# A transformer block on eight cores: w_qkv laid out as six pieces, q and k apart from v, and a new order of calls

**Trace summary.** The page is one execution under the profiler, slowest core; times in us unless marked ns, Lnnn a source line. Parts: engine busy times, 40 slices in busy tenths (PEclk is TensorE's granted clock), DMA queues, the critical chain, the costliest instruction groups (busy, mean ns, idle before and its releaser), DMA issues.

```text
span 49.5 us, 1216 instructions; the slowest of 8 cores (48.7 to 49.5 us)
## 1 busy us (share of the span) xinstructions
PE 43.7 (88%) x384; PEld 38.1 (77%) x384; DVE 35.5 (72%) x148; ACT 30.7 (62%) x101; POOL 26.5 (53%) x42
## 2 busy tenths in 40 slices
PE   0899999596999999999999999999999999999500
PEld 0899894284858998687999898989888896999300
DVE  0053967379999999999497997988984744856620
ACT  3600550727994979799999999999089107171000
POOL 4705330140499956297807987660999994040400
PEclk9999999999999999999999999999999999999998
DMA  0494799999300000000000000000000000000101
GB/s 0 112 205 98 163 293 316 285 336 337 136 2 0 0 0 13 7 0 7 0 0 0 0 13 0 0 0 0 0 0 0 13 0 0 0 0 0 53 1 52
DMA packets 1573, 3.02 MB, mean 61 GB/s; under 512 B 160, under 2 KB 1056, under 8 KB 1568
## 3 DMA queue, kind: packets, MB, share of 16 engines
q1 hardware_dynamic: 1568, 2.96, 20.6%
HBM read 2.83 MB, written 0.13 MB: 60 GB/s over the span
## 4 chain that ended last, share of the span: by engine, by line
PE 69%; DMA 14%; DVE 4%; SPq 3%; issue 3%; ACT 3%; DVEq 0%
DMA w_sb<-w_qkv 14%; PE bank L770 12%; PE bank L785 12%; PE bank L759 10%; PE bank L806 8%; PE bank L836 4%; PE bank L846 4%; PE bank L830 4%; PE bank L745 3%; PE bank L736 2%; PE bank L737 2%; PE bank L738 2%; PE bank L746 2%; PE bank L747 2%; SPq L226 2%
## 5 line engine op out<-in xcount | busy, mean ns | idle before, releaser
L273 POOL TENSOR_TENSOR probs<-probs,inv_total 128x512 f32<-128x512 f32 (+1 forms) x16 | 13.6, 865 | 9.2 <-DVE inv_total L520 9.1
L368 ACT ACTIVATE probs<-probs,neg_max 128x256 f32<-128x256 f32 (+1 forms) x32 | 14.3, 453 | 1.5 <-DVE neg_max L513 1.5
L513 DVE CUSTOM_DVE_ANT_0 probs<-bank,mask 128x256 f32<-128x256 f32 (+1 forms) x32 | 9.8, 348 | 0.7 <-PE bank L759 0.6
L770 PE MATMUL bank<-ident,probs 128*128 128x128 f32 x48 | 7.5, 279 | 0.0
L759 PE MATMUL bank<-qk 64*128 64x256 f32 (+1 forms) x64 | 6.6, 340 | 0.2 <-DVE qk L504 0.2
L770 PEld LDWEIGHTS bank<-ident,probs 128*128 128x128 f32 x48 | 5.4, 141 | 1.3 <-issue 0.5
L368 ACT ACTIVATION_READ_ACCUMULATOR probs<-probs,neg_max 128x1 f32 x32 | 6.3, 196 | 0.0
L785 PE MATMUL bank<-probsT,v_sb 128*64 128x128 f32 x96 | 6.1, 277 | 0.0
L852 PE MATMUL bank<-ident 128*128 128x128 f32 x24 | 4.7, 370 | 1.4 <-POOL ident L240 1.4
L340 ACT ACTIVATE w_hi<-w_sb 128x128 fp32r<-128x128 f32 (+2 forms) x8 | 2.9, 407 | 4.9 <-DMA w_sb<-w_qkv 4.9
L759 PEld LDWEIGHTS bank<-qk 64*128 64x128 f32 x64 | 4.6, 186 | 1.6 <-DVE qk L504 0.6
(11 more groups left out here) (92 smaller groups left out, 81.3 us busy)
## 6 DMA issues: line engine op xcount, KB each, us to landing
w_sb<-w_qkv SPq DMA_DIRECT2D x1, 768.0 KB, 8.4
wo_sb<-w_out SPq DMA_DIRECT2D x1, 512.0 KB, 9.4
wf_sb<-w_ffn SPq DMA_DIRECT2D x1, 512.0 KB, 10.2
w_sb<-w_qkv SPq DMA_DIRECT2D x2, 192.0 KB, 4.0
w_sb<-w_qkv SPq DMA_DIRECT2D x1, 384.0 KB, 6.7
x_sb<-x SPq DMA_DIRECT2D x1, 128.0 KB, 2.1
out<-y SPq DMA_DIRECT2D x2, 64.0 KB, 1.7
col_sb<-columns SPq DMA_DIRECT2D x1, 71.0 KB, 9.4
```

The costliest lines, as they stand in the source:

```text
L273: nc.gpsimd.tensor_tensor(p_, p_, inv_total[:, s].unsqueeze(2).to_broadcast([P, 2, keys(s)]), ALU.mult).then_inc(probs_ready, 1)
L368: nc.scalar.activation(p_, p_, ACT.Exp, bias=neg_max[:, s, h:h + 1], scale=-1.0, accum_out=total[:, s, h:h + 1]).then_inc(exp_done, 1)
L513: nc.vector.tensor_tensor_reduce(out=probs[:, s, h, 0:k], in0=ps_score[s][h], in1=mask[:, 2 * P - k:], scale=1.0, scalar=MASKED, op0=ALU.a ...
L770: last = nc.tensor.transpose(ps_T[c][:, o:o + P], probs[:, s, h, kt * P:(kt + 1) * P], ident[:])
```

**Starting point.**

| what | value |
|---|---|
| time, median of 3 runs | 51.6 us (51.52 to 51.61) |
| profiled execution, its own time | 51.56 us |
| its span (slowest core; the others from 48.7) | 49.5 us |
| PE busy | 43.7 us (88%), 384 matmuls |
| DVE busy | 35.5 us (72%) |
| ACT busy | 30.7 us (62%) |
| POOL busy | 26.5 us (53%) |
| DMA queue of the loads | 1568 packets, 2.96 MB |

**Reference program.**

```python
# x: (8, 256, 128); w_qkv: (128, 16, 192); w_out: (16, 64, 128); hidden 512; all float32
h = layernorm(x)
q, k, v = split(einsum('bse,ehd->bshd', h, w_qkv), 3, axis=-1)      # 16 heads of 64
logits = einsum('bqhd,bkhd->bhqk', q, k) / sqrt(64)                 # causal mask
x = x + einsum('bshd,hde->bse', softmax(logits) @ v, w_out)
h = layer_norm(layernorm(x), ln1_g, ln1_b)
h = gelu(h @ ternary_quant(w1).T + b1)
x = x + layer_norm(h, ln2_g, ln2_b) @ ternary_quant(w2).T + b2
```

**Modification.** The host lays out each of the 128 rows of w_qkv as q, k of pair 0; of pair 1; of pairs 2 and 3; v of pairs 0 to 3; q, k of pairs 4 to 7; v of pairs 4 to 7. Each of these is one DMA, six in place of four. V's weights have tiles of their own (wv_sb, wv_hi, wv_lo). The lists of calls of GpSimd, ScalarE, VectorE and TensorE are reordered.

```diff
@@ -63,9 +63,12 @@
         xn = sb("xn", [P, QT, E])
         xT_hi = sb("xT_hi", [P, S], F32R)
         xT_lo = sb("xT_lo", [P, S], F32R)
-        w_sb = sb("w_sb", [P, PAIRS, 3, PD])
-        w_hi = sb("w_hi", [P, PAIRS, 3, PD], F32R)
-        w_lo = sb("w_lo", [P, PAIRS, 3, PD], F32R)
+        w_sb = sb("w_sb", [P, PAIRS, 2, PD])
+        w_hi = sb("w_hi", [P, PAIRS, 2, PD], F32R)
+        w_lo = sb("w_lo", [P, PAIRS, 2, PD], F32R)
+        wv_sb = sb("wv_sb", [P, PAIRS, PD])
+        wv_hi = sb("wv_hi", [P, PAIRS, PD], F32R)
+        wv_lo = sb("wv_lo", [P, PAIRS, PD], F32R)
         wo_sb = sb("wo_sb", [P, PAIRS, E])
         qk = sb("qk", [P, PAIRS, 2, S])
         v_sb = sb("v_sb", [P, QT, PAIRS, PD])
@@ -147,6 +150,7 @@
 
         x_loaded = sem("x_loaded")
         w_loaded = [sem(f"w_loaded{n}") for n in range(len(W_PIECES))]
+        wv_loaded = [sem(f"wv_loaded{n}") for n in range(2)]
         wo_loaded = sem("wo_loaded")
         ffn_loaded = sem("ffn_loaded")
         columns_loaded = sem("columns_loaded")
@@ -222,8 +226,17 @@
         @block.sync
         def _(sp):
             sp.dma_start(x_sb[:], x_tiles).then_inc(x_loaded, 16)
+            place = 0
             for n, (a, z) in enumerate(W_PIECES):
-                sp.dma_start(w_sb[:, a:z], w_qkv[:, a:z]).then_inc(w_loaded[n], 16)
+                size = 2 * (z - a) * PD
+                sp.dma_start(w_sb[:, a:z].rearrange("p n c d -> p (n c d)"),
+                             w_rows[:, place:place + size]).then_inc(w_loaded[n], 16)
+                place += size
+                if n >= 2:
+                    size = HALF * PD
+                    sp.dma_start(wv_sb[:, (n - 2) * HALF:(n - 1) * HALF].rearrange("p n d -> p (n d)"),
+                                 w_rows[:, place:place + size]).then_inc(wv_loaded[n - 2], 16)
+                    place += size
             sp.dma_start(wo_sb[:], w_out).then_inc(wo_loaded, 16)
             sp.dma_start(wf_sb[:], w_ffn).then_inc(ffn_loaded, 16)
             sp.dma_start(col_sb[:], columns).then_inc(columns_loaded, 16)
@@ -263,7 +276,7 @@
                 a, z = half * HALF, (half + 1) * HALF
                 pool.wait_ge(v_w_hi, half + 1)
                 pool.wait_ge(v_w_lo, half)
-                nc.gpsimd.tensor_tensor(w_lo[:, a:z, 2], w_sb[:, a:z, 2], w_hi[:, a:z, 2].bitcast(F32),
+                nc.gpsimd.tensor_tensor(wv_lo[:, a:z], wv_sb[:, a:z], wv_hi[:, a:z].bitcast(F32),
                                         ALU.subtract).then_inc(v_w_lo, 1)
 
             def normalise(s):
@@ -304,8 +317,8 @@
             k_low(0)
             k_low(1)
             k_low(2)
+            k_low(3)
             normalise(0)
-            k_low(3)
             normalise(1)
             v_low(1)
             normalise(2)
@@ -318,13 +331,13 @@
             normalise(9)
             normalise(10)
             normalise(11)
+            w2_scale(0)
             normalise(12)
             normalise(13)
             normalise(14)
             normalise(15)
-            w2_scale(0)
+            w2_scale(1)
             ln2_power(0)
-            w2_scale(1)
             w2_halve()
             w2_add()
             ln2_power(1)
@@ -342,8 +355,8 @@
 
             def v_high(half):
                 a, z = half * HALF, (half + 1) * HALF
-                act.wait_ge(w_loaded[half + 2], 16)
-                nc.scalar.copy(w_hi[:, a:z, 2], w_sb[:, a:z, 2]).then_inc(v_w_hi, 1)
+                act.wait_ge(wv_loaded[half], 16)
+                nc.scalar.copy(wv_hi[:, a:z], wv_sb[:, a:z]).then_inc(v_w_hi, 1)
 
             def q_first():
 
@@ -394,53 +407,53 @@
             w_high(0, 1)
             w_high(1, 0)
             w_high(1, 1)
+            w_high(2, 0)
             q_first()
-            w_high(2, 0)
             w_high(2, 1)
             v_high(0)
+            w_high(3, 0)
             exponential(0, 0)
-            exponential(0, 1)
-            w_high(3, 0)
             w_high(3, 1)
             v_high(1)
+            exponential(0, 1)
             exponential(1, 0)
             exponential(1, 1)
-            probsT_copy(0)
             weight_sum(0)
+            weight_sum(1)
             exponential(2, 0)
+            exponential(2, 1)
             probsT_copy(1)
-            exponential(2, 1)
-            weight_sum(1)
             exponential(3, 0)
             exponential(3, 1)
+            probsT_copy(0)
             exponential(4, 0)
             exponential(4, 1)
             exponential(5, 0)
             exponential(5, 1)
             exponential(6, 0)
             probsT_copy(2)
-            probsT_copy(3)
             exponential(6, 1)
             exponential(7, 0)
+            probsT_copy(3)
             exponential(7, 1)
             exponential(8, 0)
+            probsT_copy(4)
             exponential(8, 1)
             exponential(9, 0)
+            probsT_copy(5)
             exponential(9, 1)
-            probsT_copy(5)
-            probsT_copy(4)
             exponential(10, 0)
             exponential(10, 1)
             exponential(11, 0)
             probsT_copy(6)
+            probsT_copy(7)
             exponential(11, 1)
             exponential(12, 0)
             exponential(12, 1)
-            probsT_copy(7)
             exponential(13, 0)
             exponential(13, 1)
+            probsT_copy(8)
             exponential(14, 0)
-            probsT_copy(8)
             exponential(14, 1)
             exponential(15, 0)
             probsT_copy(9)
@@ -534,7 +547,7 @@
 
                 a, z = half * HALF, (half + 1) * HALF
                 dve.wait_ge(v_w_hi, half + 1)
-                nc.vector.tensor_tensor(w_lo[:, a:z, 2], w_sb[:, a:z, 2], w_hi[:, a:z, 2].bitcast(F32),
+                nc.vector.tensor_tensor(wv_lo[:, a:z], wv_sb[:, a:z], wv_hi[:, a:z].bitcast(F32),
                                         ALU.subtract).then_inc(v_w_lo, 1)
 
             def weight_means():
@@ -629,71 +642,71 @@
                 nc.vector.scalar_tensor_tensor(out=y[:, f], in0=centred[:, f], scalar=r3[:, f:f + 1],
                                                in1=x_bias[:, f], op0=ALU.mult, op1=ALU.add).then_inc(y_ready, 1)
 
+            xT_high(0)
             q_low(0)
-            xT_high(0)
             xT_high(1)
             xT_low(0)
             xT_low(1)
             q_low(1)
             k_first()
+            q_low(2)
             qk_copy(1)
-            q_low(2)
             v_low(0)
+            qk_copy(2)
             mask_and_max(0)
-            qk_copy(2)
             qk_copy(3)
-            invert(0)
-            mask_and_max(1)
             q_low(3)
             v_copy(0)
+            invert(0)
+            v_copy(1)
+            mask_and_max(1)
+            qk_copy(4)
             invert(1)
-            v_copy(1)
+            qk_copy(5)
             mask_and_max(2)
-            qk_copy(4)
-            qk_copy(5)
+            qk_copy(6)
             mask_and_max(3)
+            qk_copy(7)
             invert(2)
-            qk_copy(6)
-            qk_copy(7)
             mask_and_max(4)
             invert(3)
             mask_and_max(5)
             invert(4)
             mask_and_max(6)
+            invert(5)
             mask_and_max(7)
-            invert(5)
+            v_copy(2)
+            invert(6)
             v_copy(3)
             mask_and_max(8)
-            v_copy(2)
             mask_and_max(9)
-            invert(6)
+            mask_and_max(10)
             invert(7)
+            mask_and_max(11)
+            mask_and_max(12)
+            invert(8)
+            out_copies(0, 4)
             weight_means()
-            invert(8)
-            mask_and_max(10)
-            mask_and_max(11)
             invert(9)
+            weight_gains()
+            mask_and_max(13)
             weight_scales()
-            mask_and_max(12)
-            out_copies(0, 4)
-            mask_and_max(13)
+            ternary_minus(1)
             invert(10)
             invert(11)
+            ternary_plus(1)
+            invert(12)
+            out_copies(4, 4)
+            invert(13)
             mask_and_max(14)
-            ternary_minus(0)
-            invert(12)
-            ternary_minus(1)
             mask_and_max(15)
-            invert(13)
-            out_copies(4, 4)
-            ternary_plus(0)
-            weight_gains()
             invert(14)
-            invert(15)
-            ternary_plus(1)
-            out_copies(8, 4)
             ln2(0)
             ln2_end(0)
+            invert(15)
+            out_copies(8, 4)
+            ternary_minus(0)
+            ternary_plus(0)
             norm_h(0)
             out_copies(12, 4)
             affine_h(0)
@@ -704,10 +717,10 @@
             affine_h(1)
             residual(0)
             ln3(0)
-            residual(1)
             subtract_mean(0)
             output(0)
             ln3(1)
+            residual(1)
             subtract_mean(1)
             output(1)
 
@@ -742,9 +755,9 @@
```

(40 more changed lines are left out.)

**After the run.** New time over old: 1.0071, so slower.

The kernel after takes 51.95 us against 51.59 us: the ratio of its runs to those of before is 1.0071, with a 95% interval of 1.0048 to 1.0094. It is slower by 0.36 us. One of its six runs, 56.52 us, in which two cores were granted 0.854 of TensorE's clock and the other six nearly all of it, is not in the ratio.

The account below looks back on a forecast made before the run. The prediction took the kernel as bound by w_qkv's loads until 8.94 us, then gapless TensorE from 12.39 to 46.5 us. Of 0.75 us gained, 0.45 us is given back: 51.6 - 0.3 = 51.3 us, range 50.5 to 52.1 us.

Parts of the forecast that it names:

- the rest of the chain, 34 us, stays: After the V projections, where TensorE ran without a gap until 46.5 us: these 34 us were taken as unchanged.
- The earlier arrival of the third piece: Load of w_qkv: third piece's q and k about 0.9 us earlier, near 8.0 us, behind 640 KB instead of 896 KB.
- The gain of 0.75 us at the V projections: On TensorE, the first two V projections end near 13.3 us instead of 14.05 us; 0.45 us of this is given back.
- ScalarE's delay: Second step's exponential starts near 15.5 us instead of 13.97 us, its mask being later; ScalarE falls up to 1 us behind.
- VectorE's low part of the last q, k piece: On VectorE, ahead of the second step's mask: the low part was to stay as long, 1.08 us.
- The strongest way to the other side: ScalarE's 1 us delay reaches steps 6 and 7's transposes whole; kernel takes 52.1 us. Slower by over 0.2%: chance 0.35.

**Why the prediction was wrong.**

The prediction said 51.3 us, slightly faster; the kernel took 51.95 us against 51.59 us.

- **The main cause of the outcome is one call in GpSimd's new list: the first scaling of w2 (1.04 us) ahead of the normalisation of step 12.** On the slowest core it started at 33.07 us, and the normalisation behind it ended at 34.68 us, while TensorE was ready for the transposes of step 12 at 34.41 us. From the values' first product to that of step 12 the kernel needed 11.04 us in place of 10.53 us. With GpSimd's list alone put back to the order of before (scaling behind the last normalisation, the second layer norm's power between the two scalings) that stretch was 10.68 us and the kernel took 51.55 us, a ratio of 0.9981 (0.9955 to 1.0008) to the kernel before. With the scaling put behind all normalisations but both scalings ahead of that power, the stretch was 10.68 us too, and the kernel took 52.66 us, as TensorE then stood 1.11 us for the normalised h.
- **VectorE's new late list probably has a part in it; this is not shown.** The scaling needs the ternary weights, which were ready at 31.76 us at the median, but it started at 32.76 us, since the inverse of step 10 came 1.37 us later than before (30.89 us in place of 29.52 us), behind the gains, a mask and the first part of a ternary comparison, and GpSimd normalised steps 10 and 11 late. With the inverse of step 10 alone put earlier the kernel took 51.99 us, no change, but the inverse of step 11 stayed late there. That both together would have removed TensorE's stand is an estimate; no run shows it.
- **The step that failed** is "the rest of the chain, 34 us, stays". The prediction worked through the new order up to 16 us and took what follows as fixed, where the chain of waits was TensorE without a gap. Such a chain says that TensorE had work, not that there was room to spare: the new order from 26 us on, put alone into the kernel before, cost 0.65 us (52.24 us, ratio 1.0119).
- **The earlier arrival of the third piece was right.** It was forecast about 0.9 us earlier, and its high part (ScalarE's first work on it) started at 7.4 us in place of 8.3 us at the median. With the six pieces alone and the old order the kernel took 51.44 us, a ratio of 0.9950 (0.9922 to 0.9977).
- **The gain of 0.75 us at the V projections, 0.3 us of which were to be left in the end, was too large.** Measured at the median, the second V projection started 0.12 us earlier, and the values' first product 0.15 us earlier. The first projection of q and k came 0.19 us later, behind a low part of a weight (0.28 us at the median, 0.47 us on the slowest core) put between two copies of x; and a mask of two parts still stood on VectorE ahead of the q, k copy for which the V projection waits. The six pieces with the old order had the values' first product at 26.10 us, the same as with the new order (26.12 us), although x arrived 0.27 us later there, so the new early order gave TensorE nothing.
- **ScalarE's delay was right in kind, and smaller.** Forecast: the second step's exponential near 15.5 us in place of 13.97 us, and ScalarE up to 1 us behind. At the median that exponential started at 14.94 us in place of 13.54 us; by step 4 the delay was 0.26 us against the kernel before and 0.43 us against the six pieces alone, as the sums over the feed-forward weights had been moved into the gap. VectorE's low part of the last q, k piece, taken as 1.08 us, took 0.68 us. With the late lists of before behind the new early ones the kernel took 51.81 us, where the six pieces alone took 51.44 us: the inverse of step 9 came 0.99 us later, and TensorE stood for the copy of outT behind it. The delay from the early part is 0.4 us of that; the new early order also puts two copies of transposed probabilities (0.57 us each) ahead of step 9's last exponential. No run takes the two apart. So the early order costs some 0.37 us with the old late lists, and the new late lists, which copy outT ahead of that inverse, added only 0.14 us on top. The two losses do not add.
- **The strongest way to the other side** named ScalarE's delay and 52.1 us. The time came near it, but by another route: in the kernel with the new late order and a ScalarE on time the stretch from the values' first product to that of step 12 is 11.04 us too.
- **The Trainium skill**, page "SBUF — State Buffer", section "Who interferes with whom", says that a VectorE instruction with two inputs in SBUF contends with a GpSimd instruction that reads SBUF. The trace agrees: in the kernel after, on all eight cores, the one normalisation of 128x256 that started beside the ternary comparison with two inputs (step 10's) took 1.10 to 1.11 us, and those of steps 8, 9 and 11 took 0.61 to 0.62 us; with step 10's inverse made earlier it was step 11's that took 1.10 us. That lengthened the line on GpSimd ahead of the scaling by 0.5 us; no run took this alone away.

Left open: whether the 0.11 us between 51.55 us (GpSimd's list put back) and 51.44 us (six pieces, all lists of before) is ScalarE's delay, VectorE's late list or noise, as the intervals of the two ratios overlap (0.9955 to 1.0008 and 0.9922 to 0.9977). In the traces the stretch to step 12's product is 10.68 us against 10.53 us. It was not tried.

**What to carry to other kernels.**

A chain that is one engine without a gap gives no measure of the slack of the others: ask of each reordered list which call now stands ahead of the next thing the full engine needs, and what that call itself waits for. A call for a later stage (the scaling of a weight) belonged here behind the producers of the current one, and just as much behind the short call that starts the next one: 1 us put between the normalisations cost 0.4 us, and the same 1 us ahead of the layer norm's power cost 1.1 us (52.66 us in place of 51.55 us). An edit meant to bring a queue forward has to free all of its inputs: with one of two late inverses moved, the wait went to the other. Compare the starts of the same work on all cores, not busy time, and test a layout and an order apart: here the layout gained and the order lost more.

**What the runs showed of the hardware.**

- TensorE's busy time did not show the stands. For the same 384 matmuls it was 43.5 to 44.5 us over the cores before and 44.1 to 45.0 us after, most of the difference between the two slowest cores lay in the filler matmuls ahead of the first projection (5.8 and 4.7 us), and the 0.32 us stand ahead of step 12's transposes is in no idle column.
- The arrival of x, the first load issued, differed by 0.6 us and more between cores of one run (2.88 to 3.49 us before, 2.96 to 3.78 us after), and in the kernel after the slowest core was one with a late x.
- The low part of the last q, k piece (128x512, two inputs) took 1.07 to 1.08 us on VectorE on all eight cores before, where GpSimd had a normalisation (1.04 us) running as it began, and 0.68 us on all eight after, where GpSimd was idle as it began.
